# A Mamba-and-FFN kernel on one core: the first two input products taken by token halves, with a reordered opening, middle and last norm

**Profile.** One profiled execution on the slowest core, in us unless ns is written; L12 is line 12 of the kernel. 1 busy time (PEld: TensorE's weight loads), 2 busy tenths in 40 slices (PEclk: granted clock), 3 DMA queues, 4 the chain that ended last, 5 costly groups with the idle time before them and its releaser, 6 DMA issues.

```text
span 470.2 us, 6410 instructions
## 1 busy us (share of the span) xinstructions
PE 459.6 (98%) x2090; PEld 370.1 (79%) x2090; DVE 340.8 (72%) x592; ACT 260.2 (55%) x508; POOL 223.0 (47%) x275
## 2 busy tenths in 40 slices
PE   7999999999999999999999999999999999999995
PEld 7887777876777878888878888888887777788885
DVE  3774787745787896685898999974867666587275
ACT  4889857878557767454432353322708666658000
POOL 6484555406641496767878200035028455741022
PEclk9999999999999999999999999999999999999999
DMA  7720322031222426334414336620300010000022
GB/s 234 260 90 0 92 89 68 2 95 40 89 91 89 135 67 202 135 118 152 136 45 135 135 133 216 194 86 0 89 1 0 0 47 24 0 1 1 0 91 89
DMA packets 14576, 40.81 MB, mean 87 GB/s; under 512 B 2384, under 2 KB 2640, under 8 KB 14544
## 3 DMA queue, kind: packets, MB, share of 16 engines
q1 hardware_dynamic: 14544, 40.41, 26.5%
HBM read 38.30 MB, written 2.10 MB: 86 GB/s over the span
## 4 chain that ended last, share of the span: by engine, by line
PE 86%; DVE 5%; ACT 5%; issue 2%; POOL 1%; POOLq 0%; DVEq 0%
PE psA L1734 6%; PE psA L1736 6%; PE psA L1749 6%; PE psA L1751 5%; PE psA L1742 3%; PE psA L1740 3%; PE psB L1945 3%; PE psB L1941 3%; PE psB L1944 3%; PE psB L1751 2%; PE psB L1749 2%; PE psB L2032 2%; PE psB L2033 2%; PE psA L1945 2%; PE psA L1941 2%
## 5 line engine op out<-in xcount | busy, mean ns | idle before, releaser
L802 POOL TENSOR_SCALAR var<-mv 128x1 f32<-128x1 f32 x16 | 4.5, 279 | 107.6 <-DVE mv L1296 103.7
L864 POOL TENSOR_TENSOR beta<-wsum,beta 128x512 fp32r<-128x512 f32 x28 | 36.4, 1321 | 21.9 <-ACT beta L1064 21.9
L1185 ACT ACTIVATE c<-c 128x512 f32<-128x512 f32 x14 | 8.9, 633 | 48.0 <-DVE c L1523 48.0
L1722 PE MATMUL psA<-xT_h,win_h 128*128 128x512 f32 x80 | 32.2, 402 | 0.0
L1723 PE MATMUL psA<-xT_l,win_h 128*128 128x512 f32 x80 | 31.3, 391 | 0.0
L1422 DVE SCALAR_TENSOR_TENSOR xbc<-psA,convw_sb,xbc 128x511 f32<-128x511 f32 (+2 forms) x36 | 26.9, 747 | 4.3 <-ACT xbc L1123 3.4
L1195 ACT ACTIVATE act_hl<-act 128x512 fp32r<-128x512 f32 x28 | 16.9, 627 | 18.4 <-PE psB L1945 12.1
L988 POOL TENSOR_TENSOR int_l<-int,int_h 128x512 fp32r<-128x512 f32 x11 | 14.3, 1296 | 17.9 <-ACT int_h L1266 17.9
L1734 PE MATMUL psA<-xT_h,beta 128*128 128x512 f32 x56 | 22.0, 393 | 0.6 <-DVE act L1539 0.3
L1573 DVE TENSOR_TENSOR act_hl<-act,act_hl 128x512 fp32r<-128x512 f32 x28 | 19.1, 686 | 3.9 <-ACT act_hl L1195 3.9
L1736 PE MATMUL psA<-xT_l,beta 128*128 128x512 f32 x56 | 21.8, 389 | 0.0
(11 more groups left out here) (346 smaller groups left out, 1602.4 us busy)
## 6 DMA issues: line engine op xcount, KB each, us to landing
raw<-in_f_gu_t SPq DMA_DIRECT2D x22, 512.0 KB, 3.8
raw<-in_w_gu_t SPq DMA_DIRECT2D x14, 512.0 KB, 3.9
raw<-in_f_dn_t SPq DMA_DIRECT2D x10, 512.0 KB, 3.5
raw<-in_w_gu_t SPq DMA_DIRECT2D x14, 256.0 KB, 2.9
raw<-in_w_dn_t SPq DMA_DIRECT2D x7, 512.0 KB, 3.3
raw<-in_w_in_t SPq DMA_DIRECT2D x5, 512.0 KB, 4.3
x<-in_hidden SPq DMA_DIRECT2D x8, 256.0 KB, 5.1
out<-x SPq DMA_DIRECT2D x7, 256.0 KB, 2.0
```

What stands on the lines that cost most here:

```text
L864: nc.gpsimd.tensor_tensor(beta[:, f % 2, 1, cols], wsum[:, f % 2, cols], beta[:, f % 2, 0, cols].bitcast(F32), ALU.subtract).then_inc(gb_l ...
L1722: nc.tensor.matmul(ps, sh, mh, start=i == 0, stop=False)
```

**Old kernel.**

| what | before |
|---|---|
| median of 3 runs | 471.88 us (471.79 to 473.1) |
| profiled execution | 472.09 us, span 470.2 us |
| PE busy | 459.6 us, 98% |
| PEld busy | 370.1 us, 79% |
| DVE busy | 340.8 us, 72% |
| ACT busy | 260.2 us, 55% |
| POOL busy | 223.0 us, 47% |

**Task.**

```python
def rmsnorm(x, w): return x * rsqrt(mean(x * x, axis=-1) + EPS) * w

# block 1, x: (2, 512, 512)
h = rmsnorm(x, ln1_w)
zxbcdt = h @ w_in.T                       # z 512, xs 128, B 128, C 512, dt 4 columns
xBC = silu(causal_conv4(xBC) + conv_b)
dt = softplus(dt + dt_bias); A = -exp(A_log)
...                                       # scan over 4 chunks of 128 tokens, 4 heads
y = (Y + D * xs) * silu(z)
h = x + y @ w_out.T
h2 = rmsnorm(h, ln2_w)
a = h + (silu(h2 @ gate_w.T) * (h2 @ up_w.T)) @ down_w.T   # inner width 1792
x = layernorm(x + a)
# block 2: weights rounded to -1, 0, 1 times one scale; inner width 1376
x = layernorm(x + ((x @ qg.T) * (x @ qu.T)) @ qd.T)
```

**Modification.**

- The opening: SP loads the four tiles, then `ln1` (spread over the partitions by the host instead of by the transfer), then the first weight tile, and only then the six small constants. ACT splits the first weight tile ahead of the turned tiles. The products 0 and 1 of batch 0 are cut by tokens: for tiles 0 and 1 high by high (`halfhigh`) and high by low (`halflow`, 256 columns), then the same for tiles 2 and 3, then the low weights for all 512 columns. `dt` of batch 0 comes behind product 1. DVE makes the low part of the first weight tile behind the four `xT_l`. The diagonal matrix of D is built later.
- Spare transposes: 24 ahead of the first turn for 30, and 4 and 2 behind tiles 1 and 2 for 11, 8 and 9 behind tiles 1, 2 and 3.
- The tiles of batch 1: 6 and 7 are both turned behind product 6.
- The first product of batch 1 takes all its high-by-high matmuls first and waits for the low parts behind them; that form is used where the tiles have just been turned.
- The low part of `a22` for gate tiles 1 and 2 comes behind p7 of tile 0; for the later tiles, too, it comes one step later.
- The end: DVE's norm of tile 6 stands between the two halves of tile 7.

```diff
@@ -77,20 +77,30 @@
     steps += [("norm1", t) for t in range(NC)]
-    steps += [("turn1", 0), ("turn1", 1), ("prepare",), ("turn1", 2), ("turn1", 3), load("in", 0)]
-    steps += [("dt", 0), load("in", 1), load("in", 2)]
+    steps += [load("in", 0), ("turn1", 0), ("turn1", 1), ("turn1", 2), ("turn1", 3), ("halfhigh", 0), ("halfhigh", 1),
+              ("halflow", 0), ("halflow", 1), ("low1",)]
+    steps += [load("in", 1), ("prepare",), load("in", 2)]
     parts = scan_parts(0)
         steps += before + [("inproj", 0, j)]
+        if j == 1:
+            steps.append(("dt", 0))
         if j in (0, 1):
             steps.append(("scale1", NC + j - 1))
-        if NC <= j < 2 * NC:
+        if NC <= j < NX + 1:
             steps.append(("turn1", j))
+        if j == NX:
+            steps.append(("turn1", j + 1))
+        if j == NC:
+            steps.append(("diagonal",))
         if j == NX:
@@ -167,7 +177,7 @@
     steps += [("t34", NC - 1), ("p2", NPRE - 2), ("trest", NC - 1), ("tlast", NC - 1), ("a22", 0), load("gb", 1),
-              ("a22", 1), ("p2", NPRE - 1)]
+              ("p2", NPRE - 1)]
     assert not later and NPRE == NX + NZ + 1
@@ -190,8 +200,13 @@
         if f + 2 < FM:
-            steps += [load("gb", f + 2), ("a22", f + 2)]
+            steps.append(load("gb", f + 2))
+        if 1 <= f < FM - 2:
+            steps.append(("a22", f + 2))
         steps.append(("p7", f))
+        if f == 0:
+            steps += [("a22", 1), ("a22", 2)]
         if f < NPRE:
@@ -292,6 +307,7 @@
         steps += [("ffndown1", c), ("ffnsum", 1, c)] + ([("ln2", 1, c - 1)] if c else [])
+    steps.append(("ffnhalf",))
     steps.append(("ln2", 1, NC - 1))
@@ -305,8 +321,8 @@
-WARM_UP = 30
-KEEP_WARM = {1: 11, 2: 8, 3: 9}
+WARM_UP = 24
+KEEP_WARM = {1: 4, 2: 2}
 IN_ON_DVE = 2
@@ -321,7 +337,9 @@
             a.append(("dt", *at))
-        elif kind == "inproj":
+        elif kind == "halfhigh":
+            a.append(("in", 0, *at))
+        elif kind == "inproj" and at not in ([0, 0], [0, 1], (0, 0), (0, 1)):
             a.append(("in", *at))
@@ -753,18 +771,10 @@
             sources = {"in": w_in, "out": w_out, "ga": w_gu, "gb": w_gu, "dn": w_dn, "sumgu": f_gu, "qgu": f_gu, "sumdn": f_dn, "qdn": f_dn}
-            load_x(0)
-            load_x(1)
-            sp.dma_start(ln1_sb[:], ln1_w.to_broadcast([P, D])).then_inc(ln1_loaded, 16)
-            for t in range(2, NC):
+            for t in range(NC):
                 load_x(t)
-            sp.dma_start(wdt_raw[:], w_dt).then_inc(consts_loaded, 16)
-            sp.dma_start(alog_sb[:], a_log.to_broadcast([P, H])).then_inc(consts_loaded, 16)
-            sp.dma_start(dtb_sb[:], dt_bias.to_broadcast([P, H])).then_inc(consts_loaded, 16)
-            sp.dma_start(dskip_sb[:], d_skip.to_broadcast([P, H])).then_inc(consts_loaded, 16)
-            sp.dma_start(convw_sb[:], conv_w).then_inc(consts_loaded, 16)
-            sp.dma_start(convb_sb[:], conv_b).then_inc(consts_loaded, 16)
+            sp.dma_start(ln1_sb[:], ln1_w).then_inc(ln1_loaded, 16)
             for n, (kind, *at) in enumerate(LOADS):
@@ -773,6 +783,13 @@
                 sp.dma_start(raw[:, n % RAW_SLOTS, 0:wide], src[:, 0:wide]).then_inc(raw_loaded[n % RAW_SLOTS], 16)
+                if n == 0:
+                    sp.dma_start(wdt_raw[:], w_dt).then_inc(consts_loaded, 16)
+                    sp.dma_start(convw_sb[:], conv_w).then_inc(consts_loaded, 16)
+                    sp.dma_start(convb_sb[:], conv_b).then_inc(consts_loaded, 16)
+                    sp.dma_start(alog_sb[:], a_log.to_broadcast([P, H])).then_inc(consts_loaded, 16)
+                    sp.dma_start(dtb_sb[:], dt_bias.to_broadcast([P, H])).then_inc(consts_loaded, 16)
+                    sp.dma_start(dskip_sb[:], d_skip.to_broadcast([P, H])).then_inc(consts_loaded, 16)
                 if n == 1:
@@ -831,6 +848,9 @@
+            def diagonal():
+                pool.wait_ge(consts_loaded, N_CONST)
                 nc.gpsimd.tensor_tensor(heads(diag_d[:]), ident[:].unsqueeze(1).to_broadcast([P, H, P]),
@@ -923,6 +943,8 @@
                     prepare()
+                elif kind == "diagonal":
+                    diagonal()
                 elif kind == "load" and at[0] in INPROJ[IN_ON_DVE:]:
@@ -1362,9 +1384,9 @@
                     turned(step)
-                elif kind == "load" and at[0] in INPROJ[:IN_ON_DVE]:
-
-                    n = at[0]
+                elif kind == "low1" or kind == "load" and at[0] in INPROJ[1:IN_ON_DVE]:
+                    n = at[0] if at else INPROJ[0]
                     high, low = split_parts(n)
@@ -1670,19 +1692,21 @@
                         .then_inc(int_low[1], 1)
-                elif step == ("ffnsum", 1, NC - 1):
-                    t = tile_of(step)
+                elif step in (("ffnsum", 1, NC - 1), ("ffnhalf",)):
+                    t = NT - 1
+                    i = 0 if at else 1
+                    cols = halves_of_tile[i]
+                    job = ("ffndown", 1, NC - 1 + i)
                     v.wait_ge(ln1_ready, t + 1)
-                    for i, cols in enumerate(halves_of_tile):
-                        job = ("ffndown", 1, at[1] + i)
-                        v.wait_ge(*done_b(job))
-                        nc.vector.scalar_tensor_tensor(out=x[:, t, cols], in0=bank_b(job)[:, cols],
-                                                       scalar=scl[:, 13:14], in1=x[:, t, cols], op0=ALU.mult,
-                                                       op1=ALU.add).then_inc(half_summed, 1)
-                        v.wait_ge(half_summed, i + 1)
-                        v.wait_ge(bn_ready, NT + t)
-                        link(nc.vector.bn_stats(bn6[:, i, :], x[:, t, cols]))
-                    nc.vector.bn_aggr(mv[:, NT + t, :], bn6[:]).then_inc(bn_ready, 1)
+                    v.wait_ge(*done_b(job))
+                    nc.vector.scalar_tensor_tensor(out=x[:, t, cols], in0=bank_b(job)[:, cols], scalar=scl[:, 13:14],
+                                                   in1=x[:, t, cols], op0=ALU.mult, op1=ALU.add)\
+                        .then_inc(half_summed, 1)
+                    v.wait_ge(half_summed, i + 1)
+                    v.wait_ge(bn_ready, NT + t)
+                    link(nc.vector.bn_stats(bn6[:, i, :], x[:, t, cols]))
+                    if i:
+                        nc.vector.bn_aggr(mv[:, NT + t, :], bn6[:]).then_inc(bn_ready, 1)
                 elif kind == "ffnsum":
@@ -1715,11 +1739,16 @@
-            def split_product(ps, parts, low_weights):
+            def split_product(ps, parts, low_weights, low_moving=()):
                     nc.tensor.matmul(ps, sh, mh, start=i == 0, stop=False)
+                    if not low_moving:
+                        nc.tensor.matmul(ps, sh, ml, start=False, stop=False)
+                for turned in low_moving:
+                    pe.wait_ge(*freed_b(turned))
+                for sh, _, _, ml in parts if low_moving else ():
                     nc.tensor.matmul(ps, sh, ml, start=False, stop=False)
@@ -1773,6 +1802,9 @@
                 done.then_inc(b_done, 1)
+            def of_input(j, k):
+                return slice(2 * P * k + P * (j % 2), 2 * P * k + P * (j % 2) + P)
@@ -1825,15 +1857,50 @@
                     done.then_inc(b_done, 1)
+                elif kind == "halfhigh":
+                    j = at[0]
+                    if j == 0:
+                        pe.wait_ge(xTh_ready, TURNS.index(("turn1", 1)) + 1)
+                        pe.wait_ge(in_high_ready, 1)
+                    ps = open_a(("in", 0, j))
+                    for k in range(KD):
+                        nc.tensor.matmul(ps[:, 0:L // 2], win_h[:, 0, of_input(j, k)], xT_h[:, k, 0:L // 2],
+                                         start=k == 0, stop=False)
+                elif kind == "halflow":
+                    j = at[0]
+                    for c in range(2):
+                        pe.wait_ge(*freed_b(("turn1", c)))
+                    for k in range(KD):
+                        nc.tensor.matmul(bank_a(("in", 0, j))[:, 0:L // 2], win_h[:, 0, of_input(j, k)],
+                                         xT_l[:, k, 0:L // 2], start=False, stop=False)
+                elif step in (("inproj", 0, 0), ("inproj", 0, 1)):
+                    j = at[1]
+                    ps = bank_a(("in", 0, j))
+                    pe.wait_ge(xTh_ready, TURNS.index(("turn1", NC - 1)) + 1)
+                    for k in range(KD):
+                        nc.tensor.matmul(ps[:, L // 2:L], win_h[:, 0, of_input(j, k)], xT_h[:, k, L // 2:L],
+                                         start=False, stop=False)
+                    for c in range(2, NC):
+                        pe.wait_ge(*freed_b(("turn1", c)))
+                    for k in range(KD):
+                        nc.tensor.matmul(ps[:, L // 2:L], win_h[:, 0, of_input(j, k)], xT_l[:, k, L // 2:L],
+                                         start=False, stop=False)
```

(14 more changed lines are left out.)

**Predicted.** PE, busy 98% of the span, was taken to set the time. Opening 1.8, first gate tile 0.6 and tail 0.2 sum to 2.6 us; with about 0.3 back as waits, 471.88 - 2.3 = 469.6 us, range 468.0 to 471.3.

**After the run.** About level: a run takes 0.43% less time than it did.

The kernel after takes 470.18 us (median of 6 runs, 469.58 to 470.97); before took 472.18 us beside it. The ratio is 0.9957, 95% interval 0.9946 to 0.9967, or 1.6 to 2.5 us less. The profiled execution took 470.05 us.

The account below looks back on a forecast made before the run.

Parts of the forecast that it names:

- Opening, at product 2: Start of batch 0's third input product on PE: about 1.8 us earlier, from splitting the first weight tile sooner.
- the wait for the low part of that tile: In the opening, PE waits about 1 us for the first weight tile's low part, which DVE ends near 14 us.
- Opening, at the end: The opening's 1.8 us counted towards the total time, with about 0.3 us perhaps lost again.
- a part, about 0.3 us, may come back as waits of PE: Right after the opening, where ACT is nearly full: about 0.3 us of the gain may return as PE waits.
- First gate tile: PE's 0.76 us wait at p4 for L1517: 0.6 us comes back with one `a22` part gone from in front.
- End: Tail: DVE's norm of tile 6, 0.50 us, runs beside POOL's deviation; taking it away frees at most 0.2 us.
- The way to slower: Opening: fewer spare transposes make PE pause, its clock falls, products 0 and 1 run at half rate: 473.5 us; slower 0.08.

**Why the prediction was right, and which of its steps was wrong.**

It said 469.6 us, 2.3 us faster, range 468.0 to 471.3; measured were 2.0 us less and 470.18 us. That the total came out is partly luck: the opening was worth 0.7 to 1.0 us less than the 1.5 left to it in the sum (1.8 less 0.3 of waits), and the earlier turn of tile 7, which the sum left out, and a larger gain at the first gate tile made up for most of it.

- **What the 2.0 us are.** By the traces, 0.9 us won by 55 us from the new opening and the earlier turn of tile 7 together, 0.9 us at p4 of the first gate tile (the product that uses `a22`), 0.1 us at the end. The largest single cause that stands by itself is the a22 move: with its old order put back alone the kernel took 471.27 us, 0.8 us more than the change by the two ratios, give or take 0.65, and PE waited again at p4, 0.92 us in that trace. With the old order and the old turn of tile 7, p4 started at 174.12 us for 173.20, from a level start 18 matmuls earlier.
- **Opening, at product 2: right.** The forecast was that PE starts the third input product of batch 0 1.8 us earlier, by an estimated landing and split of the first weight tile; it is 2.03 us (18.36 for 20.39). ACT began the split at 8.36 us, where 8.5 was assumed for the landing. One part of the working was off: the wait for the low part of that tile, forecast as about 1 us, was 0.2.
- **Opening, at the end: wrong.** The step that failed is "a part, about 0.3 us, may come back as waits of PE"; 1.2 to 1.5 of the 2.03 us did, by the traces. With the old opening and all else of the change the kernel took 470.31 us, where the change took 470.18 (ratios 0.9955 and 0.9957, each give or take 0.001). After the change PE was not what held the stretch from 16 to 54 us: ACT and DVE were, one chain without a PE link, from ACT's split of the third weight tile to DVE's state copy. ACT could start that chain only 0.92 us earlier, because the third weight tile landed at 16.0 us, and the copy of `dt`'s product, 0.47 us, moved into it. DVE's state copy is thus 0.45 us earlier, and PE's further lead turned into waits: twice for the scaled tiles 4 and 5, once for the scan's input, 0.66 us for the state copy. How much of the 2.0 us is the opening's is not settled closer than nothing to 0.9: it won 0.82 us at 55 us with tiles 6 and 7 turned as before, 0.48 on top of their earlier turn (54.68 us for 55.16), and nothing by the medians with everything else of the change in place.
- **The turn of tile 7: left out of the sum.** It removes the wait of 0.68 us of PE for the turned tile ahead of `dt` of batch 1. Alone it gave 0.4 us (ratio 0.9992, 0.9983 to 1.0002, so not clear of zero), and 0.43 at 55 us in the trace, since PE then met the same late state copy.
- **First gate tile: right in kind, low in size.** Of PE's wait for DVE's sum (L1517) ahead of p4, 0.6 us was to come back; the wait of 0.76 us went whole, and PE's lead over the kernel before grew by 0.92 us, from 0.87 eighteen matmuls earlier (168.97 for 169.84) to 1.79 at p4 (173.20 for 174.99). The 0.76 us is counted from the modelled end of the matmul ahead, 0.39 us after its start, while matmuls that wait for nothing start 0.23 us apart; so the wait cost about 0.16 us more than it shows. The forecast also counted only one of the two moved parts; the other stood between `v_t` (L1511) and the awaited sum (timeline before):

```profile
173.41 0.82 DVE L1360 TENSOR_TENSOR a<-raw,a 128x256 fp32r<-128x256 f32 x1
174.16 0.69 DVE L1517 TENSOR_TENSOR psB<-psA,v_t 128x512 f32<-128x512 f32 x1
```

After the change both low parts of `a22` stand behind that sum, which is ready at 171.99 us, 1.2 us before p4 takes it:

```profile
168.84 0.95 DVE L1382 TENSOR_TENSOR a<-raw,a 128x256 fp32r<-128x256 f32 x1
169.71 0.68 DVE L1527 TENSOR_TENSOR u_t<-psA,act 128x512 f32<-128x512 f32 x1
170.50 0.69 DVE L1533 TENSOR_TENSOR v_t<-psB,u_t 128x512 f32<-128x512 f32 x1
171.29 0.70 DVE L1539 TENSOR_TENSOR psB<-psA,v_t 128x512 f32<-128x512 f32 x1
171.90 1.47 DVE L1382 TENSOR_TENSOR a<-raw,a 128x256 fp32r<-128x256 f32 x2
```

- **End: right.** Taking DVE's norm of tile 6 from behind tile 7's second half was to give at most 0.2 us. From DVE's sum of the second half to its last norm it took 2.32 us before (464.86 to 467.18) and 2.13 after (462.97 to 465.10); 0.1 us reached the span.
- **The way to slower did not come.** It was that with 30 spare transposes for 58 PE pauses, its clock falls and the kernel takes 473.5 us. The granted clock was 1.00 from 0 to 20 us, and the 16 matmuls of 256 columns at the start of products 0 and 1 took 2.0 us, 0.13 each, for 0.23 of one of 512 columns later.

**What to carry to other kernels.**

A high busy share of one engine does not say that it sets the pace in every stage: where a feeding engine is nearly full (ACT was busy 16.8 of the 18 us from 17 to 35 us), follow the chain that ended last through that stage before a lead at its start is counted. A lead has to be checked against the next point where the engine needs another one's last result; here DVE's copy of the state, for which PE waits at 54 us, came only 0.45 us earlier, while PE had started the third input product 2.03 us earlier. Where DVE works down one list, ask of each step ahead of a critical result whether anyone is waiting for it: two small low parts moved behind gave 0.8 us by the ratios.

**What the runs showed of the hardware.**

- Under the same old opening the 30 spare transposes took 5.15, 5.64, 5.63 and 6.18 us in four traces, and everything behind them moved along: `dt` of batch 0 started at 12.53, 13.01, 12.99 and 13.55 us. The Trainium skill, "TensorE: Matmul & The Clock Gate", section "What's actually happening", says that the point at which the clock rises varies by about 500 ns either way. Here the spread was about twice that: the starts of these transposes went from about 0.21 us apart to 0.11 at about 6.5 us in the trace with 5.15, 7.2 in the two with 5.6 and 8.6 in the one with 6.18, 2 us from first to last. The granted clock of the records does not show that rise: it is 1.00 from 2 to 9 us in all four.
- With the turning and the logarithm of `dt` of batch 1 moved behind the first state step, PE waited 3.07 us. The granted clock fell to 0.50 (1.2 GHz instead of 2.4) within that wait, at about 59.7 us, and rose again at about 66.2. Windows of that kernel (us, PE busy, PEclk, DMA share, GB/s):

```profile
58.00:59.00 1.00, 0.00 (x0) 1.00 0.00 0
59.00:60.00 1.00, 0.00 (x0) 0.67 0.09 20
60.00:61.00 1.00, 0.67 (x2) 0.50 0.90 270
...
65.00:66.00 1.00, 1.00 (x3) 0.50 0.00 0
66.00:67.00 1.00, 1.00 (x5) 0.91 0.00 0
```

Its matmuls of 512 columns followed each other every 0.43 us there, for 0.23 elsewhere. So a pause of 3 us cost more than itself. How much more differs from one execution to the next: one of the six took 473.43 us at a mean clock of 0.997, the others 475.81 to 476.55 at 0.991 to 0.996; and the same order with the old opening, after a pause as long, ran at 0.50 only from about 63.0 to 66.4 us. The waits of under 1.4 us in the other kernels went without such a fall; around the longest, 1.37 us, the clock stayed at 1.00.
- A low part of `a22`, 128x256, took DVE between 0.41 and about 1.5 us: both in one trace, that of the change with the old order of `a22` (0.41 at 173.59 us, two in 2.95 from 169.33). POOL was at work beside both, so that alone does not explain it; the cause stays open.
